# Four query buffers in place of two in front of the DMA transposes, and squares written to PSUM

### What is the reference?

```python
x = x + _L0_xattn_ref(_layernorm(x), ctx, ...)      # quantised matmul
x = x + _L0_ffn_ref(_layernorm(x), ...)             # 4-bit weights, silu(a) * b
x = x + _L1_xattn_ref(_layernorm(x), ctx, mask, ...)
x = x + _L1_ffn_ref(_layernorm(x), ...)             # 8 experts, argmax gate

# in _L1_xattn_ref: 32 heads of 128, 8 key/value heads
q = (hidden_states @ q_proj_w.T).reshape(B, Q, NUM_HEADS, HEAD_DIM).transpose(0, 2, 1, 3)
q = rmsnorm(q, q_norm_w)     # w * x * rsqrt(mean(x*x) + eps), over each head's 128
scores = jnp.einsum('bhqd,bhkd->bhqk', q, k) * scale + attention_mask
```

### Which lines change?

The buffers `q_nat` become four, one for each tile of a group, each with its own semaphore; they take the room of `q_square`, 4 KiB a partition. The squares of the queries, which nothing reads, are written to PSUM banks 2 and 3 instead. The waits on `q_landed` follow, and attention waits for the squares' last tiles ahead of its first scores in those banks.

```diff
-        q_square = at(112, 2 * 512, F32).rearrange("p (s n) -> p s n", s=2)
-        q_nat = [at(116 + 2 * s, 2 * D, F16) for s in range(2)]
+        q_nat = [at(112 + 2 * s, 2 * D, F16) for s in range(4)]
...
-        q_landed = [sem("q_landed0"), sem("q_landed1")]
+        q_landed = [sem(f"q_landed{t}") for t in range(T)]
...
-                sp.dma_start_transpose(heads[:, :, (t % QT) * P:(t % QT + 1) * P], q_nat[t % 2]).then_inc(
-                    q_landed[t % 2], 16)
+                sp.dma_start_transpose(heads[:, :, (t % QT) * P:(t % QT + 1) * P], q_nat[t]).then_inc(
+                    q_landed[t], 16)
...
-                nc.gpsimd.tensor_tensor(q_nat[t % 2][:, D:2 * D], xn[:, t % 2, :], q_nat[t % 2][:, 0:D],
+                nc.gpsimd.tensor_tensor(q_nat[t][:, D:2 * D], xn[:, t % 2, :], q_nat[t][:, 0:D],
                                         ALU.subtract).then_inc(q_cut_lo, 1)
...
-                    nc.scalar.activation(square[:, par, h * HD:(h + 1) * HD], source[:, h * HD:(h + 1) * HD],
+                    nc.scalar.activation(square[:, h * HD:(h + 1) * HD], source[:, h * HD:(h + 1) * HD],
...
-                norm_square(8 * half + i, par, k_square, bank[par])
+                norm_square(8 * half + i, par, k_square[:, par, :], bank[par])
...
-                norm_square(16 + 4 * kv + t, t % 2, q_square, bank[Q_BANKS[t]], eps_q, Q_SCALE / HD)
+                norm_square(16 + 4 * kv + t, t % 2, bank[2 + t % 2], bank[Q_BANKS[t]], eps_q, Q_SCALE / HD)
...
-                if not (isinstance(m, int) and m < 2):
-                    dve.wait_ge(q_landed[t % 2], 16 * (2 * kv + t // 2))
-                nc.vector.tensor_scalar(q_nat[t % 2][:, 0:D], xn[:, t % 2, :], 1.0, None, ALU.mult).then_inc(q_cut_hi, 1)
+                wait(dve, q_landed[t], 16 * kv)
+                nc.vector.tensor_scalar(q_nat[t][:, 0:D], xn[:, t % 2, :], 1.0, None, ALU.mult).then_inc(q_cut_hi, 1)
...
-            for slot in range(2):
-                pe.wait_ge(q_landed[slot], 16 * (T // 2))
+            for t in range(T):
+                pe.wait_ge(q_landed[t], 16)
             for u in range(8):
-                if u < 2:
+                if u < 4:
                     pe.wait_ge(n_unit, 16 + T * KV - 3 + u)
-                if u == 3:
-                    pe.wait_ge(n_unit, 16 + T * KV)
                 attend(0, u)
             for u in range(8):
                 attend(1, u)
-            for slot in range(2):
-                pe.wait_ge(q_landed[slot], 16 * (T * KV // 2))
+            for t in range(T):
+                pe.wait_ge(q_landed[t], 16 * KV)
```

### Where does the old version spend its time?

One profiled execution on the slowest core, in us unless ns is written; L12 is line 12 of the kernel. 1 busy time (PEld: TensorE's weight loads), 2 busy tenths in 40 slices (PEclk: granted clock), 3 DMA queues, 4 the chain that ended last, 5 costly groups with the idle time before them and its releaser, 6 DMA issues.

```text
span 685.1 us, 12135 instructions
## 1 busy us (share of the span) xinstructions
PE 639.6 (93%) x3281; PEld 327.0 (48%) x3282; DVE 488.3 (71%) x1114; ACT 406.6 (59%) x1115; POOL 246.1 (36%) x203
## 2 busy tenths in 40 slices
PE   4979999999997989977999999999999999995997
PEld 1435544444443434434666666666666444443443
DVE  4896976576668776857888888888888555377423
ACT  4757335645554766666788888888888444342201
POOL 0480014444401444546556566665656000003000
PEclk9999999999999999998999999999999999997899
DMA  7911104344211677683000000000000354610001
GB/s 233 416 63 61 63 0 155 122 186 153 107 61 21 145 165 194 157 211 93 1 1 0 0 0 0 0 0 0 0 0 0 145 207 166 240 62 0 1 1 62
DMA packets 44428, 59.79 MB, mean 87 GB/s; under 512 B 35176, under 2 KB 35304, under 8 KB 40560
## 3 DMA queue, kind: packets, MB, share of 16 engines
q1 hardware_dynamic: 44400, 59.45, 27.2%
HBM read 50.00 MB, written 1.05 MB: 75 GB/s over the span
## 4 chain that ended last, share of the span: by engine, by line
PE 59%; issue 17%; DVE 12%; POOL 6%; ACT 4%; DMA 1%; SPq 0%; POOLq 0%; DVEq 0%; ACTq 0%
PE bank L1276 47%; PE bank L1486 8%; POOL arena L449 5%; PE bank L1577 1%; DMA arena<-in_stream 1%; DVE arena L1033 1%; DVE arena L982 1%; DVE arena L974 1%; PE bank L1611 1%; DVE arena L1030 1%; DVE arena L940 1%; POOL arena L459 1%; DVE arena L994 1%; DVE arena L797 1%; DVE arena L860 1%
## 5 line engine op out<-in xcount | busy, mean ns | idle before, releaser
L1276 PE MATMUL bank<-arena 128*128 128x512 f16 (+1 forms) x2448 | 563.4, 383 | 29.2 <-DVE arena L817 10.7
L1276 PEld LDWEIGHTS bank<-arena 128*128 128x128 f16 (+1 forms) x2448 | 238.9, 98 | 294.2 <-issue 23.5
L459 POOL TENSOR_TENSOR arena<-arena,inv_p 128x512 f32<-128x512 f32 x128 | 133.2, 1042 | 86.4 <-DVE inv_p L1111 86.4
L1124 DVE SCALAR_TENSOR_TENSOR arena<-bank,arena 128x512 f16<-128x512 f32 x128 | 87.9, 687 | 28.4 <-PE bank L1276 13.9
L787 DVE SCALAR_TENSOR_TENSOR arena<-arena 128x512 f16<-128x512 f32 (+1 forms) x104 | 72.3, 748 | 38.4 <-ACT arena L484 38.3
L707 ACT ACTIVATE arena<-bank 128x512 f16<-128x512 f32 x128 | 76.3, 596 | 38.3 <-PE bank L1486 38.2
L712 ACT ACTIVATE arena<-arena,nmax 128x512 f32<-128x512 f32 x128 | 91.9, 718 | 6.9 <-DVE nmax L1130 6.1
L484 ACT ACTIVATE arena<-arena 128x512 f16<-128x512 f32 (+1 forms) x104 | 57.7, 616 | 50.3 <-PE bank L1276 38.2
L1130 DVE CUSTOM_DVE_ANT_0 arena<-bank,arena 128x512 f32<-128x512 f32 x128 | 87.0, 680 | 0.8 <-POOL arena L449 0.8
L1486 PE MATMUL bank<-ident,arena 128*128 128x128 f32 x512 | 77.9, 275 | 2.9 <-POOL arena L459 2.8
L1486 PEld LDWEIGHTS bank<-ident,arena 128*128 128x128 f32 x512 | 64.3, 142 | 29.4 <-POOL arena L459 5.4
(11 more groups left out here) (145 smaller groups left out, 456.6 us busy)
## 6 DMA issues: line engine op xcount, KB each, us to landing
arena<-in_stream SPq DMA_DIRECT2D x28, 1024.0 KB, 4.9
arena<-in_ffn_scale SPq DMA_DIRECT2D x11, 768.0 KB, 4.7
arena<-in_ffn_int SPq DMA_DIRECT2D x11, 512.0 KB, 3.3
arena<-in_stream SPq DMA_DIRECT2D x8, 256.0 KB, 5.9
arena<-in_nat SPq DMA_DIRECT2D x2, 1024.0 KB, 9.9
arena<-in_x SPq DMA_DIRECT2D x1, 1024.0 KB, 7.5
out<-arena SPq DMA_DIRECT2D x4, 256.0 KB, 2.2
arena<-in_mask SPq DMA_DIRECT2D x1, 512.0 KB, 3.3
```

The lines of the kernel that those rows point to most:

```text
L459: nc.gpsimd.tensor_tensor(xn[:, u % 4, :], xn[:, u % 4, :], inv_p[:, u % 4:u % 4 + 1].broadcast_to([P, S2]), ALU.mult).then_inc(p_ready, 1)
L1124: nc.vector.scalar_tensor_tensor(pT_lo[pair][:, :, cols], bank[4 + w % 2][:].rearrange("p (k n) -> p k n", k=KT), P_SCALE, pT_hi[pair][:, ...
L1276: mm = nc.tensor.matmul(out_ap, w, m, start=start and n == 0, stop=stop and n == 3 * len(pairs) - 1, skip_group_check=True)
```

### How fast was the old version?

| | before |
|---|---|
| time, median of three | 687.63 us |
| the profiled execution's own time | 686.84 us |
| its span in the trace | 685.1 us |
| TensorE busy (matmul) | 639.6 us, 93% |
| VectorE busy | 488.3 us, 71% |
| ScalarE busy | 406.6 us, 59% |
| GpSimd busy | 246.1 us, 36% |
| granted TensorE clock, mean | 0.98 |

### Faster or slower?

Change in run time: -1.6%.

| | before | after |
|---|---|---|
| time, median of four | 687.68 us | 676.63 us |
| lowest to highest | 687.08 to 688.59 | 675.21 to 677.40 |
| span of the profiled execution | 685.1 us | 673.4 us |
| first to last cut of a high half, start to start | 91.5 us | 80.4 us |
| idle time of VectorE there, ended by a landing | 22.7 us in 8 waits | none |

The ratio is 0.9836, with a 95% interval of 0.9816 to 0.9856: 11.05 us faster.

What follows compares the result with a forecast made beforehand. It took waits for transposes and weight loads, not TensorE, to bound the query stage at 11.8 us a group; 8.4 us from seven groups plus 0.8 us at the drain made 9.2 us less, 678.4 us, range 674.5 to 684 us.

Steps and rivals of the forecast that it cites:

- Something other than TensorE sets the pace of the query stage, and TensorE's is what is left: Query stage: cuts take 11.8 us a group, TensorE's matmuls 10.4; with four buffers some 10.6 us was expected.
- The next load comes in time, though it is still issued behind the fourth transpose: Query stage: condition for reaching TensorE's 10.4 us a group; the next weight load must land in time despite its issue order.
- The squares in PSUM are worth nothing by themselves: Query stage: writing the squares to PSUM is off the critical path and saves no time alone.
- 8.4 us from seven groups, 0.8 us at the drain into attention: Query stage and its end: 1.2 us less for each of seven groups, plus about 0.8 us entering attention, 9.2 us in all.
- The transpose is late because a load stands ahead of it: Query stage: a group's first transpose stands behind a weight load landing by 271.63, lands at 272.75; VectorE idles 2.84 us.
- The way to a slower end, denser transposes that push the loads back: Query stage: every weight load 1.1 us later, half cuts waiting for it whole; 7.7 us over seven groups, 695 us, chance 0.03.

### Why was the prediction right?

The prediction gave 678.4 us and faster with 0.92; 676.63 us was measured, 11.05 us faster where 9.2 us were forecast. **The main cause is the one that it named**: with two buffers, VectorE's cut of a tile's high half waited for the DMA transpose of the tile two before it (22.7 us in eight waits, none after the change), and TensorE then waited for what VectorE had still to do. With four buffers and that one wait kept, the kernel took 687.09 us against 687.34 us before; with four buffers and the squares in SBUF, in float16, it took 674.95 us.

- *Something other than TensorE sets the pace of the query stage, and TensorE's is what is left.* Right. The cuts went from 2.95 to 2.594 us a tile; a tile's twelve matmuls, unhindered, take 2.595 us. The forecast allowed 10.6 us a group of four tiles; it is 10.4 us.
- *The next load comes in time, though it is still issued behind the fourth transpose.* Right. After the change ScalarE waited for a load once in the stage, for 0.2 us.
- *The squares in PSUM are worth nothing by themselves.* Right: alone they gave 688.08 us, 1.0006 (0.9991 to 1.0021) of before.
- *8.4 us from seven groups, 0.8 us at the drain into attention* (the stretch between the last projections and the first scores). Here the terms of the sum were mis-sized. TensorE's stretch from the fourth tile's projection to the third score went from 84.19 to 77.23 us, so the groups gave 6.96 us: 4.5 us of waits for weights that VectorE had cut late, 1.7 us of lower granted clock behind the longest of them, and 0.8 us not explained. The drain gave 4.13 us (TensorE's wait for the last tile's scaling fell from 4.77 to 0.64 us). The forecast read its 11.8 us a group from the cuts, which are VectorE's pace. The last group's cut waited 3.10 us for a landing, until 308.13 us, when TensorE had already projected its last tiles: that wait is in the 91.5 us from the first cut to the last, but on TensorE it stands in the drain. The two errors, -1.4 and +3.3 us, partly cancel, so that the total came this near is in part luck.
- *The transpose is late because a load stands ahead of it.* Right in part, incomplete as a reason. With two buffers and loads of 128 columns in place of 2,048, the kernel took 679.16 us, but the cuts still waited 16.4 us for landings (22.7 us before): in one cycle of that run the cut, the subtraction, the issue and the transpose's own 3.08 us already make 5.27 us from a cut to the next one of its buffer, against TensorE's 5.19 us for two tiles. The small loads also took away ScalarE's own waits for weights, 8.2 us in five waits before, so how much of the gain is the transposes' place behind the load stays open.
- *The way to a slower end, denser transposes that push the loads back.* It didn't come about. The DMA share of the stage rose from 0.71 to 0.83 and the median transpose (in 242 to 290 us) landed in 3.7 instead of 3.1 us, but no cut waited for a landing; the median load landed in 5.3 us (5.2 us before).

### What carries over to other kernels?

Count the buffers of a ring by its whole round trip (cut, subtraction, issue, transfer, and whatever stands ahead of it in the same queue) divided by the pace of the engine that should bind: here 6.67 us from a cut to the next of its buffer before the change (266.08 to 272.75 us) against 2.6 us a tile. So two buffers fall short; three would do by this count, which no run tried, and with four no cut waited. The Trainium skill names the sign in "Perfetto Trace Analysis", section "Optimization Strategy": the same gap repeating on the engine that should be saturated can mean that there isn't room for the next tile, by the number of buffers. Here the number of buffers was the reason, but the regular gap stood on VectorE (eight waits, 22.7 us), while TensorE, which should be saturated, showed four short waits for weights (4.5 us in all) and one of 4.8 us at the stage's end. So size the gain on the engine that will bind, stage end included, and not from the pace of the engine that waits.

### What was not expected of the hardware?

A square with its sum is shorter into PSUM, but four in a row are not. Groups of the page after, the queries' squares and their reads, and the key stage's squares into SBUF (mean ns behind the busy time):

```profile
L503 ACT ACTIVATE bank<-bank 128x128 f32<-128x128 f32 x128 | 33.7, 264 | 16.8 <-PE bank L1274 16.3
...
L503 ACT ACTIVATE arena<-bank 128x128 f32<-128x128 f32 x64 | 16.8, 276 | 16.9 <-PE bank L1274 16.9
...
L503 ACT ACTIVATION_READ_ACCUMULATOR bank<-bank 128x1 f32 x128 | 24.0, 187 | 0.0
```

One takes 264 instead of 276 ns. The Trainium skill, "ScalarE: Activation LUTs", section "Step-by-step: what each stage is for", calls PSUM the lower-latency destination of an ACTIVATE, and this row agrees. But from the first of four squares to the root behind them it took 1.25 us (255.18 to 256.43 us, after) where the squares to SBUF took 1.18 us (267.00 to 268.18 us, before): in SBUF they overlap more (one starts every 0.26 us, into PSUM every 0.28 us). ScalarE's busy time rose, from 406.6 to 409.3 us; with four buffers and the squares in SBUF it was 406.4 us.
